# A decoder layer on one core: bias product and first batch moved into the preparation, zeroing of the slots moved into period 0, a projection in three split products, the first expert's weights loaded earlier

### Which function is being tuned?

```
# x (32, 256, 256), fside (32, 256, 256), ctx (32, 77, 256), mask (32, 16, 256, 256)
x = layernorm(x + linear_attention(x, Wqkv, Wproj, bproj))          # 16 heads of 16, feature elu + 1
x = layernorm(x + cross_attention(x, fside, mask, grid=ctx))        # 16 heads of 64
x = layernorm(x + experts(x))                                       # 8 experts, the best one per token
...
# linear_attention
out = (q @ kv) * z
out = out @ Wproj.T + bproj
# cross_attention: 256 keys of fside under the mask, and 77 grid keys of ctx without one
k, v = fside @ Wk.T + bk, fside @ Wv.T + bv
gk, gv = ctx @ Wgk.T + bgk, ctx @ Wgv.T + bgv
att = softmax(concat(where(mask, -inf, q @ k.T * scale), q @ gk.T * scale))
out = (att @ concat(v, gv)) @ Wo.T + bo
# experts: each token's row goes to a slot of its best expert, 512 slots per expert
h = gelu(dispatch @ wi)
out = tokens + weight * (h @ wo)
```

### Which lines change?

Five things are done. The transposes of the value bias go into the last group of the grid, in a turn of the ring of value banks, and the product with wo follows at the end of that group, on that ring. The inputs of batch 0 are loaded in the preparation and split and biased there by GpSimd. The 16 zeroing transfers are issued in four parts in period 0. The matrix wproj is split in the preparation, and the linear attention's output is split by ScalarE and by one more subtraction on VectorE, so that the projection runs as three products of halves. The wi and wo of the first expert get memory of their own, which holds the grid's output buffers during the preparation, and are loaded in the last attending period; the experts' block splits them ahead of the slots.

```diff
+        wi_first = keep.enter_context(nc.sbuf_tensor("wi_first", [P, KC, I], F32))
+        wo_first = keep.enter_context(nc.sbuf_tensor("wo_first", [P, IT, C], F32))
...
-                wqkv=split("wqkv", [P, KC, 3 * C]), wproj=sb("wproj", [P, KC, C]), wq=split("wq", [P, KC, XF]),
+                wqkv=split("wqkv", [P, KC, 3 * C]), wproj=split("wproj", [P, KC, C]), wq=split("wq", [P, KC, XF]),
...
+                row_bias=sb("row_bias", [P, 4, C]), 
+                gk_out=wi_first[:, :, :].rearrange("p k i -> p (k i)")[:, 0:OUTS * GROUP].rearrange(
+                    "p (n g) -> p n g", n=OUTS),
+                gv_out=wo_first[:, :, :].rearrange("p f c -> p (f c)").rearrange("p (n c) -> p n c", n=VOUTS), gk_stored=sems("gk_stored", OUTS), gv_stored=sems("gv_stored", VOUTS))
...
+        for w, name in ((wgk, "wgk"), (wgv, "wgv"), (weights.wo, "wo"), (weights.wqkv, "wqkv"), (weights.wv, "wv"),
+                        (weights.wk, "wk"), (weights.wq, "wq")):
+            if name == "wo":
+                stages += [(io[name][:, k * 4:k * 4 + 4, :].rearrange("p j c -> p (j c)"),
+                            [h[:, k * 4:k * 4 + 4, :].rearrange("p j c -> p (j c)") for h in w]) for k in range(KC)]
...
+        stages.append((io["wproj"].rearrange("p k c -> p (k c)"),
+                       [h[:, :, :].rearrange("p k c -> p (k c)") for h in weights.wproj]))
         first = 2 * KC
-        whole = ((weights.wproj, "wproj"), (weights.wgate, "wgate"), (weights.row_bias, "row_bias"))
+        whole = ((weights.wgate, "wgate"), (weights.row_bias, "row_bias"))
...
+                if n == n_turned - 4:
+                    sp.dma_start(inputs.x_t_in[:, :, :], batch_of(io["x_t"], 0)).then_inc(inputs.x_t_loaded, 16)
+                    sp.dma_start(inputs.x_in[:, :, :], batch_of(io["x"], 0)).then_inc(inputs.x_loaded, 16)
+                    sp.dma_start(inputs.f_t_in[:, :, :], batch_of(io["f_t"], 0)[:, :, 0:S]).then_inc(inputs.f_t_loaded, 16)
...
+            def turn_bias():
+                pe.wait_ge(gv_ready, n_turned - VOUTS + 1)
+                pe.wait_ge(weights_loaded, 16 * (len(whole) + 1))
+                pe.wait_ge(biases_loaded, 16 * 2)
+                for j in range(PAIRS):
+                    mm = pe.transpose(gv_ps[n_turned % VOUTS][:, j * P:j * P + P], v_bias[:, 0, j * P:j * P + P],
+                                      consts[:, 0:P])
+                mm.then_inc(gv_full, 1)
+            def bias_product():
+                pe.wait_ge(gv_ready, n_bias - VOUTS + 1)
+                pe.wait_ge(stage_split, wo_split)
+                for j in range(PAIRS):
+                    for i, w in enumerate(weights.wo):
+                        mm = pe.matmul(gv_ps[n_bias % VOUTS][:, 0:C], bv_rows[:, j, :], w[:, j, :].bitcast(F32),
+                                       start=(j == 0 and i == 0), stop=(j == PAIRS - 1 and i == 1))
                 mm.then_inc(gv_full, 1)
...
                 for j in range(PAIRS):
                     keys(PAIRS * g + j, g, j)
-                    if g == 0 and j == 0:
+                    if g == 0 and j == 1:
                         pe.wait_ge(stage_split, first)
+                    if g == last and j == 0:
+                        turn_bias()
                     if j % 2 == 1 and done < len(tiles) and tiles[done][0] == g:
-                        _, t, rows, _ = tiles[done]
-                        values(done, g, t, rows)
+                        _, t, rows, _, turn = tiles[done]
+                        values(done, g, t, rows, turn)
                         done += 1
+            bias_product()
             pe.wait_ge(stage_split, len(stages))
-            pe.wait_ge(weights_loaded, 16 * (len(whole) + 1))
-            pe.wait_ge(biases_loaded, 16 * 2)
-            pe.wait_ge(gk_ready, n_gk)
-            for j in range(PAIRS):
-                mm = pe.transpose(gk_ps[j // 4][:, j % 4 * P:j % 4 * P + P], v_bias[:, 0, j * P:j * P + P], consts[:, 0:P])
-                if j % 4 == 3:
-                    mm.then_inc(bv_full, 1)
-            pe.wait_ge(bv_ready, 2)
-            pe.wait_ge(gv_ready, n_gv)
-            for j in range(PAIRS):
-                for i, w in enumerate(weights.wo):
-                    mm = pe.matmul(gv_ps[0][:, 0:C], bv_rows[:, j, :], w[:, j, :].bitcast(F32), start=(j == 0 and i == 0),
-                                   stop=(j == PAIRS - 1 and i == 1))
-            mm.then_inc(bo_full, 1)
...
-            for n, (g, t, rows, token) in enumerate(value_tiles()):
...
+            for n, (g, t, rows, token, turn) in enumerate(value_tiles()):
+                if n == n_turned:
+                    dve.wait_ge(gv_full, n_turned + 1)
+                    dve.tensor_copy(bv_rows[:, :, :].rearrange("p j q -> p (j q)"), gv_ps[n_turned % VOUTS][:, :]
+                                    ).then_inc(gv_ready, 1)
...
-            for i in range(2):
-                dve.wait_ge(bv_full, i + 1)
-                dve.tensor_copy(bv_rows[:, 4 * i:4 * i + 4, :], gk_ps[i][:, :].rearrange("p (j q) -> p j q", j=4)
-                                ).then_inc(bv_ready, 1)
...
                 pool.tensor_tensor(lo, src, hi.bitcast(F32), ALU.subtract).then_inc(ctx_split, 1)
...
+            for loaded, src, halves, rounded, ready in (
+                    (inputs.x_t_loaded, inputs.x_t_in, inputs.x_t, inputs.x_rounded, inputs.x_split),
+                    (inputs.f_t_loaded, inputs.f_t_in, inputs.f_t, inputs.f_rounded, inputs.f_split)):
+                pool.wait_ge(loaded, 16)
+                pool.tensor_copy(halves[0][:, :, :], src[:, :, :]).then_inc(rounded, 1)
+                pool.wait_ge(rounded, 1)
+                pool.tensor_tensor(halves[1][:, :, :], src[:, :, :], halves[0][:, :, :].bitcast(F32), ALU.subtract
+                                   ).then_inc(ready, 1)
+            pool.wait_ge(inputs.x_loaded, 16)
+            pool.wait_ge(weights_loaded, 16 * (len(whole) + 1))
+            for t in range(TT):
+                add = pool.tensor_tensor(inputs.x_in[:, t, :], inputs.x_in[:, t, :], weights.row_bias[:, 0, :], ALU.add)
+            add.then_inc(inputs.x_bias_ready, 1)
...
+            def zero_slots(n):
+                if n == 0:
+                    sp.wait_ge(pool_zeros, 1)
+                slot_rows = slots_dram.rearrange("(n p t) c -> n p (t c)", p=P, t=TT)
+                for i in range(n * ZEROED // 4, (n + 1) * ZEROED // 4):
+                    sp.dma_start(slot_rows[i], flat(row)).then_inc(slots_zeroed, 16)
...
+                if attend and not front:
+                    sp.dma_start(wi_first[:, :, :], io["wi"][0]).then_inc(first_loaded[0], 16)
+                    sp.dma_start(wo_first[:, :, :], io["wo_e"][0]).then_inc(first_loaded[1], 16)
                 if attend:
                     load_mask(p, 2)
                     load_grid_keys(p, 2)
                     load_grid_values(p, 1)
+                if is_zero(p):
+                    zero_slots(0)
+                if attend:
                     load_grid_keys(p, 3)
                     load_mask(p, 3)
+                if is_zero(p):
+                    zero_slots(1)
+                if attend:
                     load_grid_keys(p, 4)
+                if is_zero(p):
+                    zero_slots(2)
+                if attend:
                     load_grid_keys(p, 5)
+                if is_zero(p):
+                    zero_slots(3)
...
-            load_x_t(0)
-            load_f_t(0)
...
-            load_x(0)
-            sp.wait_ge(pool_zeros, 1)
-            slot_rows = slots_dram.rearrange("(n p t) c -> n p (t c)", p=P, t=TT)
-            for n in range(ZEROED):
-                sp.dma_start(slot_rows[n], flat(row)).then_inc(slots_zeroed, 16)
             periods(sp, period)
...
                         for t in range(TT):
-                            mm = multiply(ps[:, t * C:t * C + C], lin_at[:, :, t * P:t * P + P], wproj, KC)
+                            mm = multiply(ps[:, t * C:t * C + C], part(lin_at, slice(t * P, t * P + P)), wproj, KC)
                         mm.then_inc(lin_proj_full, 1)
...
                         act.wait_ge(lin_t_full, n + 1)
-                        act.activation(flat(lin_at), score[1][:, :], ACT.Copy).then_inc(lin_at_ready, 1)
+                        act.activation(flat(lin_at[0]), score[1][:, :], ACT.Copy).then_inc(lin_at_rounded, 1)
...
+            def linear_rest(n):
+                dve.wait_ge(lin_at_rounded, n + 1)
+                dve.tensor_tensor(flat(lin_at[1]), score[1][:, :], plain(flat(lin_at[0])), ALU.subtract
+                                  ).then_inc(lin_at_ready, 1)
...
+                        if j == 4:
+                            linear_rest(p + 1)
                         if j == 5:
                             linear_residual(p + 1, link)
...
-                        if front:
+                        if front and not is_zero(n):
                             split_x(n)
...
-                        split_f(n)
```

(124 more changed lines are left out.)

### Where does the old version spend its time?

How to read it: one execution, slowest core, us unless ns; L and a number is a source line. 1 busy time by engine, 2 the same in 40 slices (tenths; PEclk the granted TensorE clock), 3 DMA queues, 4 the chain that set the end, 5 groups by cost and what they waited for, 6 DMA issues and landing times. The chain is left out here.

```text
span 2592.2 us, 64759 instructions
## 1 busy us (share of the span) xinstructions
PE 2499.6 (96%) x17680; PEld 2002.0 (77%) x17680; DVE 1675.4 (65%) x6261; ACT 1655.3 (64%) x4560; POOL 1468.1 (57%) x1446
## 2 busy tenths in 40 slices
PE   7979999999999999999999999999999999994998
PEld 6857777877777777777777777777777778773997
DVE  3335676666666666766666666676666766663775
ACT  3327666666666666666666666666666666663664
POOL 1125666666666666666666666666666666662122
PEclk9989999999999999999999999999999999996999
DMA  7661111111111111111111111111111111102341
GB/s 257 218 193 39 51 50 43 44 40 46 50 48 46 44 47 45 48 45 41 46 45 44 43 42 44 44 43 40 40 32 43 44 42 43 39 25 94 123 171 70
DMA packets 119967, 165.41 MB, mean 64 GB/s; under 512 B 55574, under 2 KB 69910, under 8 KB 117742
## 3 DMA queue, kind: packets, MB, share of 16 engines
q1 hardware_dynamic: 106350, 142.77, 18.5%
q0 software_dynamic: 6656, 11.93, 1.2%
q10 hardware_dynamic: 6912, 10.10, 1.1%
HBM read 115.83 MB, written 58.03 MB: 67 GB/s over the span
## 5 line engine op out<-in xcount | busy, mean ns | idle before, releaser
L1262 POOL TENSOR_SCALAR prob<-prob,inv_total 128x333 f32<-128x333 f32 x512 | 598.0, 1176 | 609.3 <-DVE inv_total L1009 609.3
L1003 DVE CUSTOM_DVE_ANT_0 masked<-score,mask_add 128x333 f32<-128x333 f32 x1024 | 475.7, 502 | 578.9 <-PE score L702 560.8
L887 ACT ACTIVATE prob<-masked,low 128x333 f32<-128x333 f32 x1024 | 575.9, 564 | 251.9 <-DVE low L1003 251.9
L894 ACT ACTIVATE prob_t<-prt 128x384 f32<-128x384 f32 x1024 | 474.6, 492 | 101.4 <-PE prt L726 98.9
L726 PE MATMUL prt<-consts,prob 128*128 128x128 f32 x3072 | 466.4, 274 | 6.8 <-POOL prob L1262 5.9
L740 PE MATMUL proj<-prob_t,v_s 128*64 128x256 f32 (+1 forms) x3072 | 388.6, 388 | 0.6 <-ACT prob_t L894 0.6
L726 PEld LDWEIGHTS prt<-consts,prob 128*128 128x128 f32 x3072 | 356.0, 141 | 28.4 <-issue 8.6
L702 PE MATMUL score<-k_s,q_s 64*128 64x333 f32 x2048 | 363.9, 468 | 0.0
L740 PEld LDWEIGHTS proj<-prob_t,v_s 128*64 128x64 f32 (+1 forms) x3072 | 198.0, 136 | 192.0 <-issue 117.2
L1236 POOL TENSOR_SCALAR mask_add<-mask_in 128x1024 bf16<-128x1024 uint8 x256 | 274.2, 1071 | 28.2 <-DMA mask_in<-in_mask 6.7
L1014 DVE TENSOR_SCALAR prob<-prob,inv_total 128x333 f32<-128x333 f32 x512 | 271.6, 530 | 18.2
(11 more groups left out here) (199 smaller groups left out, 5609.9 us busy)
## 6 DMA issues: line engine op xcount, KB each, us to landing
mask_in<-in_mask SPq DMA_DIRECT2D x128, 256.0 KB, 2.8
v_s<-gv_dram SPq DMA_DIRECT2D x64, 154.0 KB
k_s<-gk_dram SPq DMA_DIRECT2D x256, 38.5 KB, 1.8
gk_dram<-gk_out ACTq DMA_DIRECT2D x40, 231.0 KB, 4.0
slots_dram<-row SPq DMA_DIRECT2D x16, 514.0 KB, 8.8
slots_in<-slots_dram SPq DMA_DIRECT2D x8, 1028.0 KB, 5.7
gv_dram<-gv_out SPq DMA_DIRECT2D x16, 512.0 KB, 3.3
x_t_in<-in_x_t SPq DMA_DIRECT2D x32, 256.0 KB, 2.6
```

The source lines that it names most:

```text
L887: act.activation(prob[:, m, 0:NK], masked[:, m, :], ACT.Exp, bias=low[:, c:c + 1], scale=-1.0, accum_out=total[:, c:c + 1]).then_inc(prob_ ...
L894: act.activation(prob_t[:, i, :, t * P:t * P + P], prt[m % 2][:, 0:PW].rearrange("p (k q) -> p k q", k=3), ACT.Copy).then_inc(prob_t_ready, 1)
L1003: dve.tensor_tensor_reduce(masked[:, m, :], score[m][:, 0:NK], mask_add[:, c % (4 * RING), :], -SCALE, 3e38, ALU.add, ALU.min, low[:, c:c ...
L1262: pool.tensor_scalar(prob[:, m, 0:NK], prob[:, m, 0:NK], inv_total[:, c:c + 1], None, ALU.mult).then_inc(pool_weighted, 1)
```

### What were the times without the change?

| what | before |
|---|---|
| time, median of three runs | 2596.85 us |
| profiled execution: its time, its span | 2593.98 us, 2592.2 us |
| TensorE (PE) busy | 2499.6 us, 96% of the span |
| VectorE (DVE), ScalarE (ACT), GpSimd (POOL) busy | 1675.4, 1655.3, 1468.1 us |
| mean granted clock of TensorE | 0.987 of full speed |
| transfers that zero the slots (`slots_dram<-row`) | 16 of 514 KB, 8.8 us from issue to landing |

### What happened to the run time?

The kernel now needs 0.78% less time.

The changed kernel takes 2575.61 us (median of six runs, 2574.41 to 2576.09). Six runs of the kernel before, on the same chip, have a median of 2595.84 us. The ratio is 0.9922, with a 95% interval of 0.9909 to 0.9934: 20 us less. The forecast was 2575 us. The profiled execution has a span of 2574.2 us, where the one of before has 2592.2 us: 18.0 us less.

What follows compares the result with a forecast made beforehand. TensorE, busy 96% of the span, was taken to set the time. Start 8.5, steady periods 11 and end 4 sum to 23.5 us, or 2573 us; at most 2 us for zeroing gives 2575 us, range 2564 to 2588.

Steps and rivals of the forecast that it cites:

- Steady periods: Projection by wproj in each of 32 batches: split products save about 0.4 us each, 13 us, counted as 11 us.
- Start: Between the grid's last group and the first attention scores: TensorE's waits shrink, 8.5 us in all.
- the wait for x_t: Before the first scores, TensorE waits 5.7 us for the first batch's split x_t; 3.5 us counted as gain.
- that for f_t: Before the first scores, TensorE waits 4.9 us for the first batch's split f_t; 3 us counted as gain.
- the turned bias: At the grid's last group, TensorE waits 0.9 us for turned bias rows; turning them inside the group gains 1 us.
- transfers that no longer queue behind the zeroing: At the start, transfers no longer queue behind the slots' zeroing: 1 us gain.
- End: Experts' first product waits 3.9 us for split weights; loading them in the last period and splitting before the slots gains 4 us.
- Zeroing: 16 transfers of 514 KB move into period 0 in four parts: charged at most 2 us.
- the strongest way to a slower kernel: Grid keys of pairs 3 to 6 queue behind zeroing, 8.8 us per part; without steady gain 2620 us; slower overall 0.05.

### Why was the prediction right, and where its terms were off?

The forecast was 2575 us, 2564 to 2588, and 2575.61 us was measured. The main cause of the gain, about half of it, is the projection by wproj in three split products. The period became 0.35 us shorter, 67.72 us in place of 68.07 us, and the stretch from the first scores to the experts 11.1 us shorter, of 18.0 us between the two profiled spans. With that projection alone put back to plain f32, the period went back to 68.03 us and the time to 2584.41 us, ratio 0.9961 [0.9947, 0.9975], against 0.9922 [0.9909, 0.9934] for the change; over 30 periods it took back 9.3 of 10.45 us.

**Steady periods: counted 11 us, measured 11.1 us.** The reasoning was that TensorE is the limit there, that 1.83 us of plain f32 become 1.4 us, which would be 13 us and was taken as 11, and that VectorE has room for the subtraction. The mechanism held; that the size did to 0.1 us is partly luck, as the twelve products took 1.51 us and 1.1 us of the gain has another, unknown source. VectorE did idle where the subtraction went. Its timeline in a late period, before and after:

```profile
2263.91 0.51 DVE L1003 CUSTOM_DVE_ANT_0 masked<-score,mask_add 128x333 f32<-128x333 f32 x1 [5.01 <-PE score L702]
```

```profile
2244.69 0.69 DVE L1134 TENSOR_TENSOR lin_at_lo<-score,lin_at_hi 128x512 fp32r<-128x512 f32 x1 [0.80 <-ACT lin_at_hi L1003]
...
2248.89 0.51 DVE L1080 CUSTOM_DVE_ANT_0 masked<-score,mask_add 128x333 f32<-128x333 f32 x1 [3.50 <-PE score L779]
```

Before, VectorE waited 5.0 us for the scores there; now it spends 0.8 us waiting for the rounded half and 0.7 us on the subtraction, and still waits 3.5 us. The transposes behind the projection do not wait, so what TensorE saves is what the period saves.
**Start: counted 8.5 us, measured 4.5 us.** The count was 3.5 us for the wait for x_t, 3 us for that for f_t, 1 us for the turned bias, and 1 us for transfers that no longer queue behind the zeroing. This is the term that was mis-sized most, and the part that failed most clearly is the 1 us for the turned bias. Turning it inside the grid's last group did remove the waits around it, but it took a turn of the ring of two banks (buffers used in rotation), and the ring's count also picks the buffer that a tile is stored from. So the last group's first tile landed on the buffer that the tile before had just begun to store, and TensorE waited 2.35 us for that store. Behind the wait it ran at the half clock for some 3 us. The stretch from that group's first product to the bias product took 15.81 us, against 13.58 us before: a loss of 2.2 us in place of a gain of 1 us. Some 1.6 us of it is the clock, which stayed full behind the same wait in two other kernels, where the stretch took 14.19 and 14.25 us. With the stores counted apart from the bias's turn, it took 11.68 us, 1.9 us less than before, and the kernel 2571.01 us; with the bias turned behind the group, 13.20 us and 2571.61 us.

The terms for the two waits were near: for the wait for x_t 3.5 us were counted and 2.95 measured, for that for f_t 3 us and 2.32 (a collision told below took 1.7 us of the latter). Both discounts were needed. The two waits together were 10.6 us, and with the first batch loaded and split in the second block again both came back, but the span was only 4.0 us longer and the time 2578.40 us, because GpSimd's zeroing of tiles (a wait of 2.8 us) and the chain to the first x1 (4.1 us) stand in their place. The 1 us for transfers behind the zeroing did not appear: with the zeroing put back ahead of the periods, TensorE had no new wait up to the first scores. One gain was not counted: the wait for the second split weight of the grid now comes one pair later, behind useful products; it was 2.6 us and is 0.2 us, and the last group began 2.61 us earlier, or 3.3 us counted from the grid's first product, which itself came 0.7 us later in this execution. One cost was not counted either: at the first projection TensorE waits 1.6 us for the new subtraction, where before it waited 0.9 us for ScalarE's copy, and that stretch grew by 0.55 us.

**End: counted 4 us, measured 2.3 us.** The whole wait for split weights, 3.9 us, was taken as gain. But the halves of the slots are ready only 1.4 us behind the end of their transposes in either kernel, so the first product came 2.5 us earlier. With the first expert's weights loaded and split behind the slots again the wait was 3.9 us and the kernel took 2577.34 us.

**Zeroing: charged at most 2 us, and it cost 1.7 us, but not where it was feared.** In period 0 it cost nothing: from the first scores to the next copy of the linear attention it is 37.76 us before and 37.75 us after, from that copy to the following one 66.09 and 65.67 us, and TensorE waited for no transfer there. So the strongest way to a slower kernel, grid keys queued behind the zeroing, did not happen. The cost lies ahead of period 0. Without the zeroing in the queue the masks land early, GpSimd widens them just when VectorE normalises the first x1, and those two instructions take 2.39 us in place of 0.73 us. (Before the change they took 2.03 us beside GpSimd's split of f_t, which cost nothing, as TensorE then waited for that split.) With the zeroing alone put back ahead of the periods, they took 0.73 us, the stretch from the projection to x1's transposes 6.80 us in place of 8.46 us, and the kernel 2573.93 us, which its interval doesn't tell from the change. The Trainium skill, in SBUF — State Buffer, section Who interferes with whom, says that a tensor_scalar of VectorE in a mode with two ports contends with GpSimd, and that whichever issues first blocks the other for its whole instruction. The blocking agrees, with VectorE's pair ending 0.15 us behind GpSimd's; the order does not show, as VectorE's pair started 0.06 us ahead, and no run here shows which mode it ran in.

So the gain has the sources that were named, but that the total was met to 0.6 us is luck, because the errors cancel: the start and the end were 5.6 us short of the count, the zeroing's 2 us were charged on top while its real cost already lies in the start, the medians moved by 2.2 us more than the two profiled spans did, and the forecast was reckoned from 2596.85 us, 1.0 us above the median of before that the result has.

### What carries over to other kernels?

A saving of about 0.3 us in a loop of 32 periods, on the engine that bounds it, gave 9 us, more than the rearrangements of the start and the end together (6.8 us), which removed waits of 0.9 to 5.7 us and found the next wait behind most of them. Price a removed wait by the next thing that its consumer needs, and not by its length. When something is put as a turn into a ring, look at everything that the ring's index picks: a store buffer on the same index moved by one, and the wait for it, with the clock behind it, cost more than the turn had saved.

### What did the runs show of the hardware that was not expected?

The same idle time of TensorE did not always cost clock. A wait of 2.3 to 2.4 us at the last group's first tile left a granted clock of 0.79 from 124 to 132 us in the changed kernel and in those with the late weights and the late batch, and 1.00 in those with the plain projection and with the zeroing ahead of the periods. It is worth 1.6 us of the stretch from that group's first product to the bias product (15.81 against 14.19 us). What decides between the two, no run here shows.

Two VectorE instructions of 128x256 with operands in on-chip memory took 0.73 us alone, 2.39 us beside GpSimd's mask instructions and 2.03 us beside its split of f_t: an early transfer can cost time by waking an engine that is on no path itself.
